# Layer norm sums from accumulated outputs, and new engine orders, in a four-layer graph network kernel

### What does this kernel compute?

```python
def _layernorm(x, axis=-1, eps=1e-05):
    m = jnp.mean(x, axis=axis, keepdims=True)
    v = jnp.var(x, axis=axis, keepdims=True)
    return (x - m) / jnp.sqrt(v + eps)

# layer 0: attention. h = x W; e = leaky_relu(s1 + s2) * adj; elu(softmax(e) h + beta h)
# layer 1: rel = adj.T * (q k.T), each row divided by its norm; rel v
# layer 2: normalised adjacency times x W, plus a bias
# layer 3: a gated recurrent unit, three steps over the graph:
    for _ in range(3):
        av = concatenate([adj @ h, adj @ h])
        z = sigmoid(av w3 + b3 + h u3 + bu3)
        r = sigmoid(av w4 + b4 + h u3 + bu3)
        hv = tanh(av w5 + b5 + (r * h) u5 + bu5)
        h = (1 - z) * h + z * hv
# after every layer: x = _layernorm(x + layer(x))
```

### Which lines change?

The statistics and the aggregation on VectorE are gone. The instruction that forms each residual sum now also accumulates the sum of its row. GpSimd turns the sums into minus the mean (scaled, for a bias), ScalarE squares the rows with that bias and accumulates the squares into the variance, and GpSimd makes the reciprocal root and the shift as before. Two residual sums that were one instruction over 512 elements become two over 256. The squares themselves are written to tiles that are rewritten later. The orders of all engines are new; the loop begins at turn 4 and not 5; and the start has more matmuls whose results are not used (`hold_clock`). The relation matrix is still transposed by TensorE.

```diff
--- before.py
+++ after.py
@@ -79,9 +79,9 @@
 
         ident = sb("ident", [P, P])
         minus_half = sb("minus_half", [P, NT])
-        minus_one = sb("minus_one", [P, NT])
+        parts = sb("parts", [P, 2, 2, NT])
+        eps = sb("eps", [P, 3, NT])
         slope = sb("slope", [P, NT])
-        scratch = sb("scratch", [P, 1])
         flags = sb("flags", [P, 1])
         flag = sb("flag", [1, 1])
...
         out_rows = out.rearrange("b (t p) d -> b p t d", p=P)
         FIRST, ADJ, SECOND, THIRD = 3, 2, 3, 13
+
+
+        SQUARE_SHARE = (D ** -0.5, 0.5 * D ** -0.5)
+        LAYER_EPS = (EPS, 0.25 * EPS, 4 * EPS)
+        CONSTANTS = 2 + 2 * len(SQUARE_SHARE) + len(LAYER_EPS)
...
-            turn_wa(); l0_s2_rows(0, 0); turn_matrix("adjT"); l0_s2_rows(0, 1); turn_matrix("gqk")
-            turn_matrix("wv"); hold_clock(pF[1], 16); l0_turn(0, 0); l0_turn(0, 1); l0_attend(0, 0); turn_matrix("u3"); turn_matrix("w4")
-            l0_attend(0, 1); l0_project(0, 0); l0_project(0, 1); hold_clock_after("adjT", pA[0], 24); x1_to_T(0, 0); l0_s2_rows(1, 0); turn_flags()
-            l1_y(0, 0); hold_clock(pA[0], 10); l1_v(0, 0); turn_matrix("w34"); l0_s2_rows(1, 1); l1_relation(0, 0); x1_to_T(0, 1)
-            turn_matrix("w5"); l1_turn_rel(0, 0); l1_y(0, 1); l1_out(0, 0); turn_matrix("u5"); l1_v(0, 1)
-            l0_attend(1, 0); l1_relation(0, 1); l0_project(1, 0)
+            turn_matrix("adjT"); turn_wa(); hold_clock(pF[1], 26); l0_s2_rows(0, 0); hold_clock(pF[1], 12); l0_s2_rows(0, 1); turn_matrix("gqk")
+            turn_matrix("wv"); turn_matrix("u3"); hold_clock(pF[1], 13); l0_turn(0, 0); hold_clock(pF[1], 12); l0_attend(0, 0); hold_clock(pF[1], 7); l0_turn(0, 1); l0_project(0, 0)
+            turn_matrix("w4"); l0_attend(0, 1); hold_clock_after("adjT", pA[0], 12); l0_project(0, 1); turn_matrix("w34"); hold_clock_after("wv", pR[1], 9); x1_to_T(0, 0); turn_flags()
+            l0_s2_rows(1, 0); turn_matrix("w5"); l1_y(0, 0); l1_v(0, 0); turn_matrix("u5"); l1_relation(0, 0)
+            l0_s2_rows(1, 1); x1_to_T(0, 1); l1_turn_rel(0, 0); l1_y(0, 1); l1_out(0, 0); l1_v(0, 1)
+            l0_attend(1, 0); l1_relation(0, 1); l0_project(1, 0); l1_turn_rel(0, 1)
...
+            def square_sums(o, src, small, sums, which, ready):
+
+                for k in range(NT):
+                    last = act.activation(o[:, k, :], src[:, k, :], ACT.Square, bias=small[:, 2, k:k + 1],
+                                          scale=SQUARE_SHARE[which],
+                                          accum_out=sums[:, k, 1:2])
+                last.then_inc(ready, 1)
+
+            def squares(g, b, layer):
+                s = f[b]
+                if layer == 0:
+                    act.wait_ge(s["rstd0"], 4 * g + 1)
+                    once(act, s["y_ready"], 2 * g - 1)
+                    square_sums(X1[b], Y0[b], ln0[b], mv0[b], 0, s["mean0"])
+                elif layer == 1:
+                    act.wait_ge(s["rstd_ready"], 8 * g + 1)
+                    square_sums(X2[b], Y[b], ln[b], mv[b], 0, s["mean_ready"])
+                else:
+                    act.wait_ge(s["rstd_ready"], 8 * g + 5)
+                    square_sums(XB[b], Y[b], ln[b], mv[b], 1, s["mean_ready"])
+
+            def squares3(g, b):
+                act.wait_ge(h[b]["rstd3"], 4 * g + 1)
+                square_sums(XR[b], YO[b], ln3[b], mv3[b], 0, h[b]["mean3"])
...
-            def statistics(rows_of, count, sums, means, n, done):
-                for k in range(count):
-                    dve.bn_stats(sums[:, k, :], rows_of[:, k, :]).then_inc(done, 1)
-                dve.wait_ge(done, 2 * count * n + count)
-                dve.memset(scratch[:, 0:1], 0.0)
-                for k in range(count):
-                    dve.bn_aggr(means[:, k, :], sums[:, k, :]).then_inc(done, 1)
-
-            def stats0(g, b):
-                dve.wait_ge(f[b]["y0_ready"], g + 1)
-                statistics(Y0[b], NT, st0[b], mv0[b], g, f[b]["mean0"])
-
-            def stats(g, b, layer):
-                n = 2 * g + layer - 1
-                dve.wait_ge(f[b]["y_ready"], n + 1)
-                statistics(Y[b], NT, st[b], mv[b], n, f[b]["mean_ready"])
...
                 dve.wait_ge(s["elu_ready"], g + 1)
-                dve.scalar_tensor_tensor(flat(Y0[b]), flat(E[b]), -1.0, flat(X0[b]), ALU.add,
-                                         ALU.add).then_inc(s["y0_ready"], 1)
+                for k in range(NT):
+                    last = dve.scalar_tensor_tensor(Y0[b][:, k, :], E[b][:, k, :], -1.0, X0[b][:, k, :], ALU.add,
+                                                    ALU.add, accum_out=mv0[b][:, k, 0:1])
+                last.then_inc(s["y0_ready"], 1)
...
                     last = dve.scalar_tensor_tensor(Y[b][:, k, :], pF[b][:, k * D:k * D + D],
-                                                    rn[b][:, NT + k:NT + k + 1], X1[b][:, k, :], ALU.mult, ALU.add)
+                                                    rn[b][:, NT + k:NT + k + 1], X1[b][:, k, :], ALU.mult, ALU.add,
+                                                    accum_out=mv[b][:, k, 0:1])
                 last.then_inc(s["y_ready"], 1)
...
-                    dve.tensor_tensor(flat(YO[b]), flat(YO[b]), flat(XR[b]), ALU.add).then_inc(h[b]["yo_ready"], 1)
-                    return
-                dve.wait_ge(h[b]["state_psum"], in_state(g, 2, "hN"))
-                once(dve, h[b]["out_moved"], OUT_MOVES * g)
-                dve.tensor_tensor(flat(YO[b]), pA[b][:, :], flat(XR[b]), ALU.add).then_inc(h[b]["yo_ready"], 1)
-
-            def stats3(g, b):
-                dve.wait_ge(h[b]["yo_ready"], g + 1)
-                statistics(YO[b], NT, st3[b], mv3[b], g, h[b]["mean3"])
+                    rows = YO[b]
+                else:
+                    dve.wait_ge(h[b]["state_psum"], in_state(g, 2, "hN"))
+                    once(dve, h[b]["out_moved"], OUT_MOVES * g)
+                    rows = pA[b][:, :].rearrange("p (k d) -> p k d", k=NT)
+                for k in range(NT):
+                    last = dve.scalar_tensor_tensor(YO[b][:, k, :], rows[:, k, :], 1.0, XR[b][:, k, :], ALU.mult,
+                                                    ALU.add, accum_out=mv3[b][:, k, 0:1])
+                last.then_inc(h[b]["yo_ready"], 1)
...
-            with dve.Fori(5, G) as i:
+            with dve.Fori(4, G) as i:
...
-            pool.memset(minus_one[:, :], -1.0).then_inc(c["const_ready"], 1)
+            for which, share in enumerate(SQUARE_SHARE):
+                pool.memset(parts[:, which, 0, :], -share / D).then_inc(c["const_ready"], 1)
+                pool.memset(parts[:, which, 1, :], -1.0 / D).then_inc(c["const_ready"], 1)
+            for which, e in enumerate(LAYER_EPS):
+                pool.memset(eps[:, which, :], e).then_inc(c["const_ready"], 1)
...
-            def shift_and_scale(small, means, e, factor, ready, done):
-
-                pool.tensor_tensor(small[:, 2, :], means[:, :, 0], minus_one[:, :], ALU.mult).then_inc(ready, 1)
-                pool.tensor_scalar(small[:, 0, :], means[:, :, 1], e, factor, ALU.add, ALU.mult).then_inc(ready, 1)
+            def minus_mean(small, sums, which, ready):
+
+                pool.tensor_tensor(small[:, 2:4, :], sums[:, :, 0].unsqueeze(1).broadcast_to([P, 2, NT]),
+                                   parts[:, which, :, :], ALU.mult).then_inc(ready, 1)
+
+            def shift_and_scale(small, sums, which, ready, done):
+
+                pool.tensor_tensor(small[:, 0, :], sums[:, :, 1], eps[:, which, :], ALU.add).then_inc(ready, 1)
                 pool.wait_ge(ready, done + 2)
                 pool.tensor_tensor(small[:, 1, :], small[:, 0, :], minus_half[:, :], ALU.pow).then_inc(ready, 1)
                 pool.wait_ge(ready, done + 3)
-                pool.tensor_tensor(small[:, 3, :], small[:, 2, :], small[:, 1, :], ALU.mult).then_inc(ready, 1)
+                pool.tensor_tensor(small[:, 3, :], small[:, 3, :], small[:, 1, :], ALU.mult).then_inc(ready, 1)
+
+            def center(g, b, layer):
+                if layer == 0:
+                    pool.wait_ge(f[b]["y0_ready"], g + 1)
+                    minus_mean(ln0[b], mv0[b], 0, f[b]["rstd0"])
+                else:
+                    pool.wait_ge(f[b]["y_ready"], 2 * g + layer)
+                    minus_mean(ln[b], mv[b], layer - 1, f[b]["rstd_ready"])
+
+            def center3(g, b):
+                pool.wait_ge(h[b]["yo_ready"], g + 1)
+                minus_mean(ln3[b], mv3[b], 0, h[b]["rstd3"])
 
             def rstd0_of(g, b):
-                pool.wait_ge(f[b]["mean0"], 2 * NT * g + 2 * NT)
-                shift_and_scale(ln0[b], mv0[b], EPS, 1.0, f[b]["rstd0"], 4 * g)
+                pool.wait_ge(f[b]["mean0"], g + 1)
+                shift_and_scale(ln0[b], mv0[b], 0, f[b]["rstd0"], 4 * g)
 
```

More of the change, by code:

```diff
@@ L416, in last_turns @@
+                at(3, store, 1)
             def last_turns():
[L418 to L421, removed]
@@ L423, in last_turns @@
```

(156 more changed lines are left out.)

606 lines of the change are left out of this document (241 added, 365 removed).

### What does the profiler show before the change?

One profiled execution on the slowest core, in us unless ns is written; L12 is line 12 of the kernel. 1 busy time (PEld: TensorE's weight loads), 2 busy tenths in 40 slices (PEclk: granted clock), 3 DMA queues, 4 the chain that ended last, 5 costly groups with the idle time before them and its releaser, 6 DMA issues.

```text
span 1259.5 us, 29245 instructions
## 1 busy us (share of the span) xinstructions
PE 1204.4 (96%) x10043; PEld 1186.4 (94%) x10043; DVE 1103.2 (88%) x2589; ACT 878.4 (70%) x1997; POOL 449.0 (36%) x714
## 2 busy tenths in 40 slices
PE   5889999999999999999999999999999999999986
PEld 4779999999999999999999999999999999999985
DVE  6888899988989999998999999999998999987765
ACT  4667767776776777777676777777677777776654
POOL 1333334233344334334443433343433334332311
PEclk9999999999999999999999999999999999999998
DMA  4213442425443434535343453534444253443230
GB/s 150 51 35 52 84 77 51 84 52 102 79 91 58 91 58 85 92 66 100 57 83 60 92 92 57 93 59 88 70 92 84 50 100 58 80 88 51 51 68 27
DMA packets 528261, 93.03 MB, mean 74 GB/s; under 512 B 504400, under 2 KB 523344, under 8 KB 528208
## 3 DMA queue, kind: packets, MB, share of 16 engines
q1 hardware_dynamic: 528208, 92.33, 39.3%
HBM read 44.05 MB, written 39.85 MB: 67 GB/s over the span
## 4 chain that ended last, share of the span: by engine, by line
PE 70%; DVE 16%; ACT 6%; issue 4%; DMA 3%; SPq 1%; POOL 0%; ACTq 0%; DVEq 0%; POOLq 0%
PE relation L443 18%; PE gates L443 14%; PE aggregate L443 12%; PE attention L443 7%; PE gates L632 6%; PE aggregate L661 5%; PE aggregate L668 3%; PE gates L639 3%; PE aggregate L462 2%; DVE hT L1528 2%; DVE E L1371 2%; DVE E L1357 2%; DVE rhs_lo L1329 1%; DMA x_kept<-hv 1%; DVE hv L1523 1%
## 5 line engine op out<-in xcount | busy, mean ns | idle before, releaser
L443 PE MATMUL gates<-aT_hi,w_hi 128*128 128x256 f32 x768 | 218.8, 285 | 3.1 <-DVE aT_lo L1329 2.9
L443 PE MATMUL gates<-aT_lo,w_hi 128*128 128x256 f32 x768 | 214.6, 279 | 0.0
L443 PE MATMUL gates<-aT_hi,w_lo 128*128 128x256 f32 x768 | 214.3, 279 | 0.0
L1779 POOL TENSOR_TENSOR ln<-mv,minus_one 128x2 f32<-128x2 f32 x128 | 45.3, 354 | 340.5 <-DVE mv L1338 338.0
L443 PEld LDWEIGHTS gates<-aT_hi,w_hi 128*128 128x128 f32 x768 | 144.5, 188 | 4.4 <-issue 3.0
L443 PEld LDWEIGHTS gates<-aT_lo,w_hi 128*128 128x128 f32 x768 | 144.5, 188 | 0.0
L443 PEld LDWEIGHTS gates<-aT_hi,w_lo 128*128 128x128 f32 x768 | 144.3, 188 | 0.0
L1039 ACT ACTIVATE tr<-gates,br 128x256 f32<-128x256 f32 x192 | 80.3, 472 | 43.9 <-PE gates L443 43.9
L1055 ACT ACTIVATE hv<-aggregate,bh 128x256 f32<-128x256 f32 x192 | 80.5, 474 | 41.1 <-PE aggregate L668 40.7
L443 PE MATMUL aggregate<-aT_hi,w_hi 128*128 128x256 f32 x384 | 107.7, 280 | 0.0
L443 PE MATMUL aggregate<-aT_lo,w_hi 128*128 128x256 f32 x384 | 107.3, 279 | 0.0
(11 more groups left out here) (210 smaller groups left out, 4582.6 us busy)
## 6 DMA issues: line engine op xcount, KB each, us to landing
X<-in_x_dram SPq DMA_DIRECT2D x32, 256.0 KB, 2.9
XR<-XH SPq DMA_DIRECT2D x32, 256.0 KB, 3.1
out_dram<-YO SPq DMA_DIRECT2D x32, 256.0 KB, 3.4
p_kept<-E SPq DMA_DIRECT2D x30, 256.0 KB, 3.3
E<-p_kept SPq DMA_DIRECT2D x120, 64.0 KB, 2.4
x_kept<-SQ SPq DMA_DIRECT2D x30, 256.0 KB, 3.2
rel<-x_kept SPq DMA_DIRECT2D x120, 64.0 KB, 2.4
x_kept<-hv SPq DMA_DIRECT2D x30, 256.0 KB, 3.3
```

The costliest lines, as they stand in the source:

```text
L443: mm = pe.matmul(o, l, r, start=start and j == 0, stop=stop and j == len(terms) - 1, skip_group_check=True)
L1779: pool.tensor_tensor(small[:, 2, :], means[:, :, 0], minus_one[:, :], ALU.mult).then_inc(ready, 1)
```

### How fast was the old version?

| | |
|---|---|
| measured, median of 3 runs | 1264.27 us (1260.34 to 1265.54) |
| the profiled execution | 1261.35 us, its span 1259.5 us |
| TensorE busy | 1204.4 us, 96% of the span |
| VectorE busy | 1103.2 us, 88% |
| ScalarE busy | 878.4 us, 70% |
| GpSimd busy | 449.0 us, 36% |
| chain that ended last | TensorE 70%, VectorE 16%, ScalarE 6%, issue 4%, DMA 3% |

### What did the forecast say?

TensorE was taken to bound the kernel. From 1264 us, 3 to 5 us gained at the start, 0 to 2 in the steady stage and 1 lost at the end made 4 less: 1260 us, between 1251 and 1270.

### Faster or slower?

Run time stayed within half a per cent, up by 0.37%.

| | before | after |
|---|---|---|
| median of 16 runs each | 1264.23 us (1260.34 to 1266.49) | 1268.40 us (1265.57 to 1271.45) |
| ratio after / before | | 1.0037, 95% interval 1.0026 to 1.0048 |
| the profiled execution | 1261.35 us | 1271.45 us, its span 1269.6 us |

The kernel is slower by 4.2 us. The execution profiled after is the longest of its 16, and the one profiled before is short for its kernel, so the two profiles lie 10.1 us apart. What follows therefore rests on the rounds of the loop, which repeat within 0.1 us, more than on the whole spans.

What follows compares the result with a forecast made beforehand.

Steps and rivals of the forecast that it cites:

- the start: First stage: VectorE busy 34 of 40 us, about ten layer norms give back some 8 us, 3 to 5 counted as gained.
- the steady stage: Between about 120 and 1180 us, TensorE busy 158.54 of 160 us: a gain of 0 to 2 us.
- the end: Last part of the kernel, where the last layer norm's longer chain is not hidden: a cost of 1 us.
- interleaved work was to hide each layer norm's longer chain: Each layer norm's chain grows by about 1 us (mean to GpSimd, back to ScalarE), hidden everywhere but in the last.
- the room of the feeding engines: VectorE and ScalarE both stand near 80 to 85% of the span, neither passing TensorE; ScalarE 86% in the steady stage.
- VectorE's relief: At the start, about ten layer norms moved off VectorE (busy 34 of 40 us) give it back some 8 us.
- The sizes of the moved work: Whole kernel: VectorE's busy time falls from 1103 to 1005 us, ScalarE's rises from 878 to about 1045.
- The way to the other side: Steady stage: ScalarE delivers high parts late, TensorE waits 1 us more in each of 16 rounds, 1276 us; slower: 0.18.

### Why was the prediction wrong?

The forecast was 1260 us, 4 us faster, out of a sum of three stages: 3 to 5 us gained at the start, 0 to 2 us in the steady stage, 1 us lost at the end. Measured were 1268.4 us, 4.2 us slower. The stated range, 1251 to 1270 us, holds this only by its width: no term of the sum came out as forecast.

- **The main cause.** One step in VectorE's new loop order, with the durations that the new layer norm brings. The step that multiplies the hidden state by the reset gate stands behind the attention mask, and GpSimd's subtraction for another low part now falls on that mask. The mask's half takes 1.36 us in place of 0.42, and the gate's product starts 2.65 us after ScalarE has its input ready. The recurrent chain behind it (high part on ScalarE, product on TensorE, tanh, new state) starts late by as much. With the two steps exchanged and nothing else changed, the round (one turn of the loop) fell from 74.59 to 73.50 us and the kernel took 1254.2 us, where the kernel before, timed beside it, took 1262.3 (ratio 0.9936, 0.9918 to 0.9955). So with this step exchanged the new kernel is 8 us faster than the kernel before, and as written the step takes away about 13.

- **Why it hit the new kernel harder.** The kernel before has the same two steps in the same order. There VectorE had its mask halves done in 0.42 us each, before GpSimd began (582.14), and the gate's product started at 582.14, only 0.60 us after its input at 581.54. It too has one held mask half in each round (1.51 us), but in the other graph's mask, and there the gate's product stands ahead of the mask (543.96 us, the held half at 547.66). In the new kernel two things are different just ahead of the mask. The layer norm's longer way (sum to GpSimd, squares on ScalarE, GpSimd again) makes ScalarE wait 1.41 us for GpSimd and VectorE 0.57 us for ScalarE. And ScalarE's new order makes the high part that GpSimd subtracts 1.9 us after it starts the rows it is made from (509.09 to 510.99), where it was 4.7 us (576.77 to 581.42). The mask now starts 0.22 us behind GpSimd's instruction and not 0.89 us ahead of it. Which of the two brought that about was not tested, and after the exchange both waits are still 1.41 and 0.57 us. How much of the 1.09 us per round is the slide, how much the collision, and how much the mask's own time, was not separated. Nor was the exchange tried in the kernel before, so part of its gain may be open to that kernel too.

- **The step that failed: interleaved work was to hide each layer norm's longer chain everywhere but in the last one.** The forecast looked at TensorE's busy share and at the room of the feeding engines (put at 80 to 86%), and neither says whether a given step comes on time in a written order. It was 0 to 2 us gained in the steady stage; measured were 0.30 us lost in each of 12 rounds, 3.6 us.

- **3 to 5 us were to be gained at the start: the profiles show none gained.** In the first 120 us TensorE's idle time fell from 28.3 to 24.8 us, but the 41 added matmuls without use fill about 4.8 us at the 0.117 us between two starts. It did 720 matmuls there and not 694, so 15 fewer of those whose results are used. VectorE's relief was real (34.08 to 28.68 us in the second 40 us), and TensorE was not further ahead for it. At the loop's entry more was lost: at 360 us the new kernel's profile is 3.2 us late. There the scatter of the hidden state goes out ahead of that of the third layer's output, and the second one's way through DRAM takes 6.2 us. With the two scatters exchanged it takes 3.5 us, and the same mark is level with the kernel before (359.41 and 359.36 us).

- **The end was to cost 1 us: mis-sized, as far as one pair of profiles shows.** From the same mark of the last rounds to the end, the new kernel takes 161.3 us and the kernel before 157.3, 4 us more. Part of it is TensorE's clock. It fell in two stretches with waits (TensorE busy 5.40 of 8 us), and in the 4 us behind them, at a mean of 0.70, TensorE did 25 matmuls where the next 4 us, at full clock, have 35:

```profile
1217.00:1221.00 4.00, 3.02 (x26) 2.81 (x24) 2.52 (x5) 2.55 (x6) 0.00 (x0) 1.00 0.78 191
1221.00:1225.00 4.00, 2.38 (x14) 2.14 (x15) 1.66 (x4) 1.63 (x3) 0.00 (x0) 0.87 0.76 154
1225.00:1229.00 4.00, 4.00 (x25) 3.82 (x24) 0.83 (x5) 0.84 (x2) 0.20 (x1) 0.70 0.00 0
1229.00:1233.00 4.00, 4.00 (x35) 4.00 (x36) 3.12 (x6) 2.69 (x6) 0.00 (x0) 1.00 0.01 4
```

  Ten matmuls fewer are about 1.2 us, an estimate at 0.117 us each. The profile of the kernel before shows a clock of 1.00 from 1199 to 1251 us. What the end costs in a median execution, and what the rest of the 4 us is, stays open.

- **The sizes of the moved work.** VectorE was put at about 1005 us and came to 1017.7, near enough. ScalarE was put at 1045 and came to 995.7: the squares and their reads were added in full, 0.59 to 0.71 us each, but they overlap, and each pair added 0.46 us. That both engines stay under TensorE was right, and it decided nothing.

- **The way to the other side** was named as ScalarE late by 1 us in 16 rounds, 1276 us. The direction was that of the result. The late engine was VectorE, and the size was 0.30 us in 12 rounds.

- **What the orders are worth.** With the old orders and the new layer norm the kernel took 1323.9 us, with the new orders and the old statistics 1327.8 us. Each half without the other costs about 5%, with the steps put where they were in these two kernels. A diff that rewrites all orders can't be forecast from the moved work alone, with the order as a small extra: a mismatch of order and work cost 15 times the result.

- **What stays open.** The scatter's order, exchanged alone, gave 1266.8 us beside 1262.3 for the kernel before (ratio 1.0027, 1.0016 to 1.0038), against 1.0037 (1.0026 to 1.0048) as written. The 3.1 us that its profile gains at the loop's entry are more than the 1.3 us between these ratios, which the intervals don't separate.

### What carries over to other kernels?

In a kernel where TensorE is 98% busy in its steady stage, follow the chain back from a TensorE wait to the first instruction whose input lay ready while its engine did something else; that is the step to move. Taking the wait itself away (putting other TensorE work ahead of it) left the round at 74.59 us, while moving the late step two engines ahead of it (VectorE's, which feeds ScalarE's) was worth about 13 us. When work is moved between engines, look again at which GpSimd instructions now run beside VectorE's instructions with two SBUF inputs.

### What did the runs show of the hardware?

VectorE's attention mask, an instruction with two inputs in SBUF, is held when it starts while a GpSimd instruction that reads SBUF runs. One half of the mask takes 0.42 us alone. In the new kernel it takes 1.36 us where it starts 0.22 us after GpSimd's subtraction of 1.30 us, and with VectorE's two steps exchanged 0.52 us where it starts 0.25 us before the end of that subtraction. In the kernel before it shows too, with another partner:

```profile
621.61 0.43 DVE L1371 CUSTOM_DVE_ANT_0 E<-E,adjN 128x256 f32<-128x256 f32 x1
...
621.96 1.51 DVE L1371 CUSTOM_DVE_ANT_0 E<-E,adjN 128x256 f32<-128x256 f32 x1
```

```profile
621.81 1.38 POOL L1770 TENSOR_TENSOR yT_lo<-rel,yT_hi 128x512 fp32r<-128x512 f32 x1 [1.74 <-ACT yT_hi L875]
```

The half that started before GpSimd's instruction took 0.43 us, the one that started during it 1.51. In all three cases the mask ends 0.27 to 0.28 us after GpSimd's instruction. It also goes the other way: in the kernel before, the GpSimd subtraction at 582.14 us takes 1.85 us, where VectorE's product with the reset gate (two inputs in SBUF, 0.68 us) starts at the same 582.14, and 1.29 to 1.30 us in the kernel after, where no such instruction starts with it. The Trainium skill, page "SBUF — State Buffer", section "Who interferes with whom", states it as a rule: "A DVE instruction with two SBUF inputs contends with a GpSimd instruction that reads SBUF", and the one that starts second blocks. These traces agree. A mean per group hides this: the mask's group shows 627 ns before and 608 after, a mixture of 0.42 us and the held halves; with the two steps exchanged it shows 450.
